# Graph network, layer 3: destination scores added on GpSimd, score spreads by transposes, norms in pieces

**Profiler page.** One profiled execution on the slowest core, in us unless ns is written; L12 is line 12 of the kernel. 1 busy time (PEld: TensorE's weight loads), 2 busy tenths in 40 slices (PEclk: granted clock), 3 DMA queues, 4 the chain that ended last, 5 costly groups with the idle time before them and its releaser, 6 DMA issues.

```text
span 431.4 us, 6508 instructions
## 1 busy us (share of the span) xinstructions
PE 413.5 (96%) x2473; PEld 360.5 (84%) x2473; DVE 334.6 (78%) x716; ACT 251.6 (58%) x389; POOL 11.1 (3%) x29
## 2 busy tenths in 40 slices
PE   7999999999999999999999999999999999999990
PEld 5888888888989889889898986887888888868890
DVE  5889898797786797797887467687597995585886
ACT  6685875853845656646657444314767884236962
POOL 1000000000000000000000000102000000000001
PEclk9999999999999999999999999999999999999996
DMA  8967758547357277175383223245457540000001
GB/s 296 366 204 257 253 206 294 186 130 275 108 195 242 79 267 243 57 262 196 109 258 120 74 76 120 74 146 180 154 177 200 183 157 2 0 2 0 2 0 74
DMA packets 25279, 67.15 MB, mean 156 GB/s; under 512 B 2144, under 2 KB 2208, under 8 KB 25248
## 3 DMA queue, kind: packets, MB, share of 16 engines
q1 hardware_dynamic: 25104, 66.71, 46.2%
q10 hardware_dynamic: 144, 0.02, 0.0%
HBM read 65.94 MB, written 0.79 MB: 155 GB/s over the span
## 4 chain that ended last, share of the span: by engine, by line
PE 87%; DVE 7%; ACT 3%; issue 1%; POOL 1%; DMA 0%; POOLq 0%; DVEq 0%; ACTq 0%
PE heads_ps L1425 27%; PE acc_ps L1455 26%; PE heads_ps L1540 12%; PE acc_ps L1480 4%; PE acc_ps L1425 3%; PE heads_ps L1595 2%; PE heads_ps L1824 2%; PE misc_ps L1569 2%; PE misc_ps L1487 2%; PE misc_ps L1510 1%; PE acc_ps L1712 1%; POOL rstd L833 1%; PE acc_ps L1487 1%; PE heads_ps L1802 1%; DVE w_lo L859 1%
## 5 line engine op out<-in xcount | busy, mean ns | idle before, releaser
L859 DVE TENSOR_TENSOR w_lo<-w_raw,w_hi 128x2304 fp32r<-128x2304 f32 (+1 forms) x48 | 109.4, 2287 | 19.0 <-ACT w_hi L539 19.0
L539 ACT ACTIVATE w_hi<-w_raw 128x2304 fp32r<-128x2304 f32 (+1 forms) x48 | 91.3, 1909 | 17.9 <-PE heads_ps L1425 13.5
L1425 PE MATMUL heads_ps<-w_hi,xt_hi 128*128 128x512 f32 x216 | 63.5, 357 | 0.0
L1425 PE MATMUL heads_ps<-w_hi,xt_lo 128*128 128x512 f32 x216 | 62.1, 350 | 0.0
L1425 PE MATMUL heads_ps<-w_lo,xt_hi 128*128 128x512 f32 x216 | 61.6, 348 | 0.0
L1455 PE MATMUL acc_ps<-w_hi,z_hi 128*128 128x512 f32 x216 | 47.4, 341 | 0.0
L1455 PE MATMUL acc_ps<-w_lo,z_hi 128*128 128x512 f32 x216 | 46.5, 337 | 0.0
L981 DVE SCALAR_TENSOR_TENSOR z<-heads_ps,bias_one,z 128x256 f32<-128x256 f32 x64 | 27.7, 478 | 24.2 <-ACT z L600 24.2
L1455 PE MATMUL acc_ps<-w_hi,z_lo 128*128 128x512 f32 x216 | 46.4, 337 | 0.0
L1455 PEld LDWEIGHTS acc_ps<-w_lo,z_hi 128*128 128x128 f32 x216 | 36.8, 188 | 4.8
L1455 PEld LDWEIGHTS acc_ps<-w_hi,z_lo 128*128 128x128 f32 x216 | 36.8, 188 | 4.8
(11 more groups left out here) (211 smaller groups left out, 675.3 us busy)
## 6 DMA issues: line engine op xcount, KB each, us to landing
w_raw<-in_L_gnn_W SPq DMA_DIRECT2D x32, 1152.0 KB, 5.6
w_raw<-in_L_gnn_W SPq DMA_DIRECT2D x16, 768.0 KB, 4.4
homes<-in_L_gnn_a_src SPq DMA_DIRECT2D x9, 384.0 KB, 5.0
homes<-in_L_gnn_a_dst SPq DMA_DIRECT2D x9, 384.0 KB, 6.4
w_raw<-in_L_gnn_W SPq DMA_DIRECT2D x6, 384.0 KB, 6.1
xb<-in_L_gnn_b SPq DMA_DIRECT2D x6, 384.0 KB, 5.4
homes<-in_L_gnn_att_src SPq DMA_DIRECT2D x4, 256.0 KB, 4.3
homes<-in_L_gnn_att_dst SPq DMA_DIRECT2D x4, 256.0 KB, 5.5
```

The source lines that it names most:

```text
L539: act.activation(w_hi[:, u % SLOTS, 0:size], w_raw[:, u % RAWS, 0:size], ACT.Copy).then_inc(split_hi, 1)
L859: dve.tensor_tensor(w_lo[:, j, 0:size], w_raw[:, u % RAWS, 0:size], w_hi[:, j, 0:size].bitcast(F32), ALU.subtract).then_inc(split_lo, 1)
L1425: ins = pe.matmul(to[:, q:q + size], x_part[:, k, tile_k], w_part[:, o + q:o + q + size], start=opens and not (shared and t == 1 and n == ...
```

**Timings so far.**

- time, median of 3 runs: 433.28 us (433.09 to 434.04)
- profiled execution: its time, its span: 433.22 us, 431.4 us
- TensorE matmuls busy: 413.5 us (96%)
- VectorE busy: 334.6 us (78%)
- ScalarE busy: 251.6 us (58%)
- GpSimd busy: 11.1 us (3%)
- mean granted clock of TensorE: 0.991

**Computes.**

```python
x = layernorm(x + L0(x)); x = layernorm(x + L1(x)); x = layernorm(x + L2(x))
# layer 3
ft = einsum('nhd,od->nho', hv, W)
a1 = sum(ft * attn_l, -1); a2 = sum(ft * attn_r, -1)
e = leaky_relu(a1[src] + a2[dst], negative_slope=0.2)
m = segment_max(e, dst)
w = exp(e - m[dst])
denom = segment_sum(w, dst)
alpha = w / maximum(denom[dst], 1e-16)
agg = segment_sum(alpha[:, :, None] * ft[src], dst)
out = relu((agg + einsum('nhd,od->nho', hv, W_res)).reshape(n, H * DOUT))
x = layernorm(x + out)
```

**Modification.** A spread becomes a transpose. In layer 3, GpSimd makes, for each pair but the first, the mask plus the destination's score, in the buffers of the weights that are no longer used; VectorE adds this in place of the mask, and ScalarE's leaky ReLU takes no scalar and 512 columns at once. The addition of epsilon moves from GpSimd to VectorE. The norms after layers 0 and 2 are written in two pieces with a signal each, and the transposes, their copies and the first products wait for pieces. The last norm and the stores go in three pieces.

```diff
         assert taken3[0] <= 5 * T * D
+        shifted = [w_raw[:, j, 0:2 * T * N].rearrange("p (c t n) -> p c t n", c=2, t=T) for j in range(RAWS)]
         weight3 = [conv_t, attn]
...
                     (4, 2, misc_ps[:, 0:2 * P].rearrange("p (k n) -> p k n", k=2))]
+        def tile_parts(t):
+            if t == 0:
+                return [(0, 4, acc_ps[:, 0:BANK].rearrange("p (k n) -> p k n", k=4)),
+                        (4, 2, acc_ps[:, BANK:D].rearrange("p (k n) -> p k n", k=2))]
+            return tile_pieces(t)
         def h_home(a):
...
             return sum(b < a for b in parted)
+        outputs = [(0, 0, D), (1, 0, D // 2), (1, D // 2, D // 2)]
         def pair_of(L, i):
...
                 load_half(n)
-            for t in range(T):
-                sp.wait_ge(x_ready, T * 3 + t + 1)
-                sp.dma_start(out[t * P:(t + 1) * P, :], x_nat[:, t, :]).then_inc(stored, 16)
-            sp.wait_ge(stored, 16 * T)
+            for n, (t, q, size) in enumerate(outputs):
+                sp.wait_ge(x_ready, T * 3 + n + 1)
+                sp.dma_start(out[t * P:(t + 1) * P, q:q + size], x_nat[:, t, q:q + size]).then_inc(stored, 16)
+            sp.wait_ge(stored, 16 * len(outputs))
         @block.scalar
...
             for t in range(T):
-                act.wait_ge(tile_turned, T + t + 1)
-                for k, blocks, ps in tile_pieces(t):
-                    ins = act.activation(xt3[:, k:k + blocks, t * P:(t + 1) * P], ps, ACT.Copy)
-                ins.then_inc(xt3_ready, 1)
+                for n, (k, blocks, ps) in enumerate(tile_parts(t)):
+                    act.wait_ge(part_turned, 2 * t + n + 1)
+                    act.activation(xt3[:, k:k + blocks, t * P:(t + 1) * P], ps, ACT.Copy).then_inc(xt3_ready, 1)
             for t in range(T):
...
                 for c in range(2):
-                    for d in range(T):
-                        act.wait_ge(masked3, 2 * T * p + T * c + d + 1)
-                        logits = pair3[p % 3][:, c, d, :]
-                        act.activation(logits, logits, ACT.Prelu, bias=score3[:, d, 1, 2 * p + c:2 * p + c + 1],
-                                       alpha=NEG_SLOPE).then_inc(rectified3, 1)
+                    if p == 0:
+                        for d in range(T):
+                            act.wait_ge(masked3, T * c + d + 1)
+                            logits = pair3[0][:, c, d, :]
+                            ins = act.activation(logits, logits, ACT.Prelu, bias=score3[:, d, 1, c:c + 1], alpha=NEG_SLOPE)
+                    else:
+                        act.wait_ge(masked3, 2 * T * p + T * (c + 1))
+                        logits = pair3[p % 3][:, c, :, :]
+                        ins = act.activation(logits, logits, ACT.Prelu, alpha=NEG_SLOPE)
+                    ins.then_inc(rectified3, 1)
                 act.wait_ge(neg_max3_ready, p + 1)
                 for c in range(2):
+                    act.wait_ge(rectified3, 2 * p + c + 1)
                     for d in range(T):
-                        act.wait_ge(rectified3, 2 * T * p + T * c + d + 1)
                         logits = pair3[p % 3][:, c, d, :]
...
                 for t in range(T):
-                    pool.wait_ge(var_ready, T * l + t + 1)
-                    pool.tensor_scalar(var_eps[:, t:t + 1], mean_var[:, t, 1:2], LN_EPS, None, ALU.add)\
-                        .then_inc(eps_added, 1)
                     pool.wait_ge(eps_added, T * l + t + 1)
...
             rstd_of(2)
+            pool.wait_ge(split_lo, split_count(len(halves) - 1))
+            pool.wait_ge(absent_ready, 1)
+            for p in range(1, H3 // 2):
+                pool.wait_ge(score3_ready, 2 * T if p >= KU else 2 * T - 1)
+                if p > RAWS:
+                    pool.wait_ge(masked3, 2 * T * (p - RAWS + 1))
+                for c in range(2):
+                    for d in range(T):
+                        pool.tensor_scalar(shifted[p % RAWS][:, c, d, :], absent[:, d, :],
+                                           score3[:, d, 1, 2 * p + c:2 * p + c + 1], None, ALU.add).then_inc(shifted3, 1)
             rstd_of(3)
...
                     .then_inc(var_ready, 1)
+                dve.wait_ge(var_ready, T * l + t + 1)
+                dve.tensor_scalar(var_eps[:, t:t + 1], mean_var[:, t, 1:2], LN_EPS, None, ALU.add).then_inc(eps_added, 1)
             def normalise(l, t):
...
                     dve.wait_ge(rstd_ready, T * l + t + 1)
-                    dve.tensor_scalar(x_nat[:, t, :], whole(t), mean_var[:, t, 0:1], rstd[:, t:t + 1],
-                                      ALU.subtract, ALU.mult).then_inc(x_ready, 1)
+                    split = BANK if l else 2 * P
+                    for cols, signal in ((slice(0, split), x_begun), (slice(split, D), x_ready)):
+                        dve.tensor_scalar(x_nat[:, t, cols], whole(t)[:, cols], mean_var[:, t, 0:1], rstd[:, t:t + 1],
+                                          ALU.subtract, ALU.mult).then_inc(signal, 1)
                 for t in range(T):
...
                     for d in range(T):
-                        dve.tensor_tensor_reduce(pair3[p % 3][:, c, d, :], src_bank(p)[:, c, :], absent[:, d, :],
+                        missing = shifted[p % RAWS][:, c, d, :] if p else absent[:, d, :]
+                        if p:
+                            dve.wait_ge(shifted3, 2 * T * (p - 1) + T * c + d + 1)
+                        dve.tensor_tensor_reduce(pair3[p % 3][:, c, d, :], src_bank(p)[:, c, :], missing,
                                                  1.0, -3e38, ALU.add, ALU.max,
                 dve.wait_ge(masked3, 2 * T * (p + 1))
-                dve.scalar_tensor_tensor(neg_top3[:, :, hs], top3[:, :, hs], -1.0, score3[:, :, 1, hs],
-                                         ALU.mult, ALU.subtract).then_inc(neg_top3_ready, 1)
+                if p:
+                    dve.tensor_scalar(neg_top3[:, :, hs], top3[:, :, hs], -1.0, None, ALU.mult).then_inc(neg_top3_ready, 1)
+                else:
+                    dve.scalar_tensor_tensor(neg_top3[:, :, hs], top3[:, :, hs], -1.0, score3[:, :, 1, hs],
+                                             ALU.mult, ALU.subtract).then_inc(neg_top3_ready, 1)
                 dve.wait_ge(neg_top3_ready, p + 1)
...
                 variance(3, t)
-            for t in range(T):
-                normalise(3, t)
+            for t, q, size in outputs:
+                dve.wait_ge(rstd_ready, T * 3 + t + 1)
+                dve.tensor_scalar(x_nat[:, t, q:q + size], y[:, t, q:q + size], mean_var[:, t, 0:1], rstd[:, t:t + 1],
+                                  ALU.subtract, ALU.mult).then_inc(x_ready, 1)
         @block.tensor
...
             def spread_column(ps, column):
-                return pe.matmul(ps, column.broadcast_to([P, P]), ident[:, :], start=True, stop=True)
+                return pe.transpose(ps, column.broadcast_to([P, P]), ident[:, :])
             def spread_scores(a):
...
                 ins.then_inc(tile_turned, 1)
+            def turn_parts(t):
+                for n, (first, blocks, ps) in enumerate(tile_parts(t)):
+                    if n:
+                        pe.wait_ge(x_ready, T * 2 + t + 1)
+                    else:
+                        pe.wait_ge(x_begun, T + t + 1)
+                    for k in range(blocks):
+                        ins = pe.transpose(ps[:, k, :], x_nat[:, t, (first + k) * P:(first + k + 1) * P], ident[:, :])
+                    ins.then_inc(part_turned, 1)
             def turn_pair(p):
...
             for s in range(T):
-                pe.wait_ge(x_ready, s + 1)
                 for p in range(XP):
+                    if p < 2:
+                        pe.wait_ge(x_ready if p else x_begun, s + 1)
                     for c in range(2):
...
             keep_warm(acc_ps[:, 0:BANK], WARM_NORM)
-            turn_tile(0, 2)
+            turn_parts(0)
             pe.wait_ge(count_t_ready, 1)
-            turn_tile(1, 2)
+            turn_parts(1)
             def spread3(p):
                 if p == 0:
+                    pe.wait_ge(score3_ready, 2 * T - 1)
+                if p == KU:
                     pe.wait_ge(score3_ready, 2 * T)
...
             for t in range(T):
-                pe.wait_ge(xt3_ready, t + 1)
                 for k in range(KD):
+                    if k in (0, 4):
+                        pe.wait_ge(xt3_ready, 2 * t + k // 4 + 1)
                     ins = product3(wide_ps(t, k // KU)[:, k % KU, :], t, k, w3[:, k, :])
```

More of the change, by code:

```diff
@@ L300, in gnn_kernel @@
         x_ready = sem("x_ready")
+        x_begun = sem("x_begun")
+        part_turned = sem("part_turned")
         xb_ready = sem("xb_ready")
@@ L313, in gnn_kernel @@
         masked3 = sem("masked3")
+        shifted3 = sem("shifted3")
         neg_top3_ready = sem("neg_top3_ready")
```

**Predicted.** Nearly the whole kernel was taken as bound by TensorE. Gains of 2.6 + 1.1 + 0.6 + 0.5 + 0.4 = 5.2 us, less 0.3 for the seams, gave 428.4 us, range 426.6 to 430.9.

**Effect.** The edit saved 1.1% of the run time.

| | before | after |
|---|---|---|
| time, median of 4 runs | 433.18 us | 428.29 us |
| profiled execution: its time, its span | 433.22 us, 431.4 us | 428.48 us, 426.7 us |

The ratio is 0.9885, with a 95% interval of 0.9868 to 0.9902: 4.9 us faster.

What follows compares the result with a forecast made beforehand.

Steps and rivals of the forecast that it cites:

- Fourteen spreads in layers 0 to 2: Layers 0 and 2: each spread on the chain falls from 0.44 to 0.22 us; 3.1 us in all, counted as 2.6.
- The 0.5 us taken off for other engines catching up: Layers 0 and 2: 2.6 us counted instead of 3.1, since ScalarE or VectorE may catch some of the spreads' gain.
- The norm's epsilon moved from GpSimd to VectorE: Norm before layer 3: GpSimd's addition, 0.23 us and a hand-over, goes; at the end, an addition that took 0.54 us.
- The norm in front of layer 3: Before layer 3: no GpSimd addition, and transposes start before all 768 columns are normalised; 0.5 us.
- Ahead of layer 3's loop: Layer 3 before its loop: halved spread of a pair, earlier first spread and wider leaky ReLUs; 1.1 us.
- the halved spread: Layer 3: a spread of a pair falls from 0.89 to 0.44 us.
- The start that no longer waits for the last score copy: Layer 3's first spread no longer waits 0.2 us for that copy.
- The wider leaky ReLU: ScalarE's second pair: two calls of 512 columns take about 1.05 us instead of four of 256 at 1.60; gives 0.5.
- Within the loop: Layer 3's loop: two spreads on the chain, 0.9 us at most; counted 0.6, as VectorE is nearly as long as TensorE.
- the sentence that 256 columns should take GpSimd 0.3 to 0.5 us: Layer 3's additions, priced from a 128x792 memset of 0.76 us; four should fit well into a pair's 3 us.
- the danger: Layer 3: additions held up beside VectorE to 1.3 us each end some 6 us late, time about 435 us; slower 0.04.
- At the end: Last norm and stores: the power meets the same wait as the addition, so only about 0.4 us, with the smaller last store.

**Why the prediction was right in its total, and which of its steps missed.**

The main cause of the 4.9 us is the spread by transposes: with that one line changed in the kernel before, the time fell from 433.27 to 429.71 us, and with that one line taken out of the changed kernel it rose from 428.29 to 432.27 (by 3.6 us, if each is set against the runs of the kernel before beside it, 433.18 and 433.52 us). The rest without transposes and without GpSimd's additions gave 1.2 us. The forecast of 428.4 us met 428.29, but with terms that were off in both directions; that it came so close was luck.

**Fourteen spreads in layers 0 to 2, counted as 2.6 us: right mechanism, counted too low.** The prediction read that two f32 matmul calls leave four records and four transposes leave four as well. Afterwards each spread is two records, 0.22 us instead of 0.44, and the full 3.1 us arrived: the norm before layer 3 begins 3.23 us earlier with transposes alone. The 0.5 us taken off for other engines catching up was not needed. Weights are nearly such a limit, though: in one profiled execution with transposes (the one with GpSimd's additions undone) a transfer of weights entered the chain in layer 2, and 0.37 us was lost there.

**The norm's epsilon moved from GpSimd to VectorE, counted only in the norm before layer 3 and at the end.** It paid in the two earlier norms, which the prediction left out: 0.2 us in the norm after layer 0 (the convolution's matmuls took 5.19 instead of 5.39 us, with or without pieces) and 0.15 us in the norm after layer 1. With what the transposes gave, layer 3's norm begins 3.59 us earlier.

**The norm in front of layer 3, forecast to give 0.5 us: missed, it gave none.** Chain of waits before:

```profile
387.75 0.58 DVE stats L1008
...
388.65 0.23 POOL var_eps L830
...
388.95 0.58 POOL rstd L833
...
389.56 1.09 DVE x_nat L1137
...
390.78 0.63 PE acc_ps L1642 x4
```

The prediction subtracted GpSimd's addition of 0.23 us because it stands on this chain. But the same VectorE normalises the first tile while the second tile's power is taken, so the chain only changed engines. Afterwards it reads 1.90 us of VectorE's normalising in one stretch, and the second tile's first transpose comes 3.04 us after the moments, as it did before (387.75 to 390.78: 3.03). With the norms whole again it came after 3.11 us, and the kernel took 428.57 us. So epsilon in front of VectorE's normalising costs there 0.08 us, and the pieces give 0.07 back.

**Ahead of layer 3's loop, forecast 1.1 us: it was 1.6.** The first mask gained 1.0 us (3.58 to 4.60), where the halved spread and an earlier start had been priced at 0.65 together. The halving gave about 0.5: with transposes alone the first mask came 7.68 us after the norm's last moments, instead of 8.18. The start that no longer waits for the last score copy had been priced at 0.2 us and gave about 0.5 more: the spread had begun after 0.26 us of idle TensorE and stood on the chain for 1.17 us, and in the kernel with neither transposes nor additions it followed without a wait and stood there for 0.91. The wider leaky ReLU gave the forecast 0.5 us by 397.74, where the second pair's first turn begins: that pair's four calls of 256 columns before, and its two of 512 after:

```profile
400.35 1.70 ACT L788 ACTIVATE homes<-homes 128x256 f32<-128x256 f32 x4
```

```profile
395.74 1.14 ACT L808 ACTIVATE homes<-homes 128x512 f32<-128x512 f32 x2
```

**Within the loop, forecast 0.6 us: missed, it lost 0.3.** The failed step is the sentence that 256 columns should take GpSimd 0.3 to 0.5 us, drawn from a memset. An addition that reads a tensor took 0.92 us, and the twenty ran one every 0.90 us, so that four take 3.6 us, more than the 3.46 us at which the pairs went before:

```profile
406.51 0.42 DVE L1301 CUSTOM_DVE_ANT_0 loops<-acc_ps,absent 128x256 f32<-128x256 f32 x1
...
409.97 0.42 DVE L1301 CUSTOM_DVE_ANT_0 homes<-acc_ps,absent 128x256 f32<-128x256 f32 x1
...
413.43 0.42 DVE L1301 CUSTOM_DVE_ANT_0 homes<-acc_ps,absent 128x256 f32<-128x256 f32 x1
```

Busy times of the changed kernel over the twenty additions:

```profile
core 0: us, PE busy (x) PEld busy (x) DVE busy (x) ACT busy (x) POOL busy (x), PEclk, DMA share, GB/s
390.50:408.60 18.10, 15.63 (x134) 14.31 (x133) 16.94 (x66) 16.46 (x37) 18.01 (x20) 1.00 0.00 1
```

GpSimd is busy in 18.01 of 18.10 us; VectorE comes next with 16.94. VectorE's last masks keep GpSimd's step, 3.60 us apart, the last one beginning 0.04 us after the last addition ended:

```profile
397.75 0.42 DVE L1339 CUSTOM_DVE_ANT_0 homes<-acc_ps,w_raw 128x256 f32<-128x256 f32 x1
...
398.22 0.42 DVE L1345 TENSOR_SCALAR homes<-homes 128x4 f32<-128x4 f32 x1
398.67 0.41 DVE L1350 SCALAR_TENSOR_TENSOR homes<-homes 128x4 f32<-128x4 f32 x1
...
401.35 0.42 DVE L1339 CUSTOM_DVE_ANT_0 loops<-acc_ps,w_raw 128x256 f32<-128x256 f32 x1
...
404.95 0.42 DVE L1339 CUSTOM_DVE_ANT_0 homes<-acc_ps,w_raw 128x256 f32<-128x256 f32 x1
...
408.55 0.42 DVE L1339 CUSTOM_DVE_ANT_0 homes<-acc_ps,w_raw 128x256 f32<-128x256 f32 x1
...
409.01 0.17 DVE L1345 TENSOR_SCALAR homes<-homes 128x4 f32<-128x4 f32 x1
...
409.22 0.16 DVE L1350 SCALAR_TENSOR_TENSOR homes<-homes 128x4 f32<-128x4 f32 x1
```

Of this the prediction had named the danger (additions of 1.3 us, six us late), but not that at 0.92 us they would set the pace already. In this kernel the pace passed from TensorE (3.46 us a pair) to GpSimd (3.60); with transposes alone it passed to ScalarE (3.19), and with additions of 128 columns, 603 ns each, it came to 3.0 to 3.1. By the last denominators the gain of 5.15 us is down to 4.87. Had the additions kept up, the forecast gain would have come: with the additions cut to 128 columns the loop, from the second pair's first turn to the last denominators, took 17.16 us, 0.8 less than the 17.97 before, where the changed kernel took 18.25. Transposes alone gave only 0.15 us there (17.82), as ScalarE, which the prediction had not counted among the limits of the loop, is busy all the time in that kernel. The additions and the wider leaky ReLU together gave nothing measurable beside matmul spreads (432.27 us with them, 432.33 without): what they gain ahead of the loop, about 0.5 us, they lose in it (0.54). Beside transposes a kernel without them took 429.22 us against 428.29, of which the traces place 0.14 us in layer 3 and 0.37 us at a weight transfer elsewhere. What the remainder is stays open.

The same rows show something else that the additions do: VectorE's small multiplication (line 1345) takes 0.42 us while GpSimd adds, and 0.17 us at 409.01 when GpSimd has finished. Each of the four that run beside additions ends 0.02 to 0.03 us after an addition ends. The Trainium skill, "SBUF — State Buffer", section "Who interferes with whom", says that GpSimd and a VectorE instruction in a 2-port mode take the shared pair of ports by an exclusive lock for the whole instruction. The changed kernel's four agree, and so does the longest, 0.94 us in the kernel with matmul spreads, which begins with an addition and ends with it. But two others in that kernel began and ended within one addition, one of them in 0.17 us (398.38 to 398.55, the addition from 398.03 to 398.96) and one in 0.35, so the traces agree only in part; that the multiplication ran in such a mode is not shown. The small instruction behind it (line 1350) took 0.41 us for each of these four, within one addition each time, and 0.16 us without additions.

**At the end, forecast 0.4 us: missed, it lost 0.17.** From the last denominators to the end of the span the gain fell from 4.87 to 4.7. VectorE's epsilon for the first tile now stands ahead of the second tile's sums, whose last moments begin at 421.26 where they began at 425.89: the gain there is 4.63, 0.24 us less; the power then began at 422.33 beside VectorE's normalising of the first tile and took 0.91 us, the wait that the prediction had said it would meet. The smaller last store gave back 0.17 us (2.72 us from the last normalising instruction to the span's end before, 2.55 after).

```profile
422.17 0.67 DVE L1419 TENSOR_SCALAR x_nat<-z,mean_var,rstd 128x768 f32<-128x768 f32 x1
423.28 0.87 DVE L1419 TENSOR_SCALAR x_nat<-z,mean_var,rstd 128x384 f32<-128x384 f32 x2 [0.44 <-POOL rstd L850]
```

The range of 426.6 to 430.9 us held the time. The gains were 3.6 us in layers 0 to 2, 0.0 at the norm, 1.6 ahead of the loop, -0.3 in it and -0.2 at the end, where 2.6, 0.5, 1.1, 0.6 and 0.4 were forecast: errors of 0.5 to 1.0 us each, which cancelled but for 0.5, and of that the forecast had taken 0.3 off.

**What to carry to other kernels.**

Count a kernel's instruction records against its calls: where an f32 matmul by the identity leaves two records and a transpose one, a copy or spread by TensorE is worth turning into a transpose wherever TensorE is the bound. Before work is moved to an idle engine, price it with a row of the same kind (reading, not only writing) and multiply by its count per period: idle for 97% of the span is no sign that it keeps up within a 3 us loop. And a short instruction on the chain of waits can only be subtracted if the engine behind it was waiting for it alone.

**What the runs showed of the hardware.**

- GpSimd's `tensor_scalar` with a per-partition scalar in f32 took 922 ns for 256 columns and 603 ns for 128, hardly varying (921 to 930), while its memset of 792 columns took 0.76 us. As an estimate from these, an addition takes 2.5 ns a column and 0.28 us fixed, and the memset at most 1 ns a column. The Trainium skill, "GPSIMD Engine Reference", section "4.1 Engine selection", calls GpSimd's elementwise work with one input roughly line-rate; the runs do not bear this out for this instruction, which took 922 ns where VectorE's mask over as many columns took 0.42 us.
- Beside GpSimd's additions, VectorE's 128x4 `tensor_scalar` took 0.40 to 0.42 us in the changed kernel and 0.17 to 0.94 in the one with matmul spreads, and 0.17 us without them; its 128x4 `scalar_tensor_tensor` took 0.16 or 0.4 us beside them, and 0.16 without; the masks, which read PSUM and one SBUF tensor, kept their 0.42 us, and so did the products with 0.68 us.
- A transpose of f32 128x128 ran at 0.11 us a call, the matmul of the same shape at 0.22 us, all at a granted clock of 1.0.
